# Layer 0's attention mask: predicated copies into two kept buffers, in place of a multiply and an add

## What was changed

Two SBUF buffers `kept` are filled once by GpSimd with `masked`. In layer 0 VectorE then copies scores from PSUM into them only where `keep`, read as 32-bit integers, is not zero; the other elements stay as they are. The reduction and the subtraction read `kept` and the subtraction writes S. The addition of `masked` is gone. VectorE waits for the two fillings ahead of its first attention pass. Layer 1 computes as before.

```diff
+        kept = sb("kept", [P, 2, UNIT, WIN])
...
             power(0, 0)
             power(1, 1)
+            pool.wait_ge(loaded["masked"], 16)
+            for b in range(2):
+                pool.tensor_copy(kept[:, b, :, :], masked[:, :].rearrange("p (u k) -> p u k", u=1)
+                                 .broadcast_to([P, UNIT, WIN])).then_inc(kept_ready, 1)
             pool.wait_ge(loaded["bo0"], 16)
...
                     if layer == 0:
-                        m = keep[rows, :].rearrange("p (x k) -> p x k", x=1).broadcast_to([WIN, UNIT, WIN])
+                        m = keep[rows, :].bitcast(U32).rearrange("p (x k) -> p x k", x=1)
+                        ins = dve.copy_predicated(kept[rows, q % 2, :, :], m.broadcast_to([WIN, UNIT, WIN]), src)
                     else:
...
-                    ins = dve.tensor_tensor(dst, src, m, ALU.mult if layer == 0 else ALU.add)
+                        ins = dve.tensor_tensor(dst.rearrange("p (h i) k -> p h i k", i=HT),
+                                                src.rearrange("p (h i) k -> p h i k", i=HT), m, ALU.add)
...
-                if layer == 0:
-                    settle()
-                    m = masked[:, :].rearrange("p (u k) -> p u k", u=1).broadcast_to([P, UNIT, WIN])
-                    step(dve.tensor_tensor(s, s, m, ALU.add))
-                settle()
-                step(dve.tensor_reduce(rowmax[:, :], s, AX.X, ALU.max))
+                source = kept[:, q % 2, :, :] if layer == 0 else s
+                settle()
+                step(dve.tensor_reduce(rowmax[:, :], source, AX.X, ALU.max))
                 settle()
                 m = rowmax[:, :].rearrange("p (u k) -> p u k", k=1).broadcast_to([P, UNIT, WIN])
-                dve.tensor_tensor(s, s, m, ALU.subtract).then_inc(shifted, 1)
+                dve.tensor_tensor(s, source, m, ALU.subtract).then_inc(shifted, 1)
...
-            dve.wait_ge(loaded["masked"], 16)
+            dve.wait_ge(kept_ready, 2)
```

More of the change, by code:

```diff
@@ L30 @@
 F32R = mybir.dt.float32r
+U32 = mybir.dt.uint32
 P = 128
@@ L269, in build @@
         consts = sem("consts")
+        kept_ready = sem("kept_ready")
         ones_ready = sem("ones_ready")
@@ L1286, in softmax_shift @@
                             .broadcast_to([WIN, 4, HT, WIN])
-                        src = src.rearrange("p (h i) k -> p h i k", i=HT)
-                        dst = dst.rearrange("p (h i) k -> p h i k", i=HT)
-                    ins = dve.tensor_tensor(dst, src, m, ALU.mult if layer == 0 else ALU.add)
+                        ins = dve.tensor_tensor(dst.rearrange("p (h i) k -> p h i k", i=HT),
+                                                src.rearrange("p (h i) k -> p h i k", i=HT), m, ALU.add)
                     if g < GROUPS - 1:
```

## The computation

```python
# layer 0
logits = einsum('bqhd,bkhd->bhqk', q, k) / sqrt(D_HEAD)
causal = triu(ones((s, s)), k=1)
logits = where(causal, NEG_MASK, logits)          # NEG_MASK = -100000.0
scores = softmax(logits, axis=-1)
attn = einsum('bhqk,bkhd->bqhd', scores, v)
...
# layer 1
scores = einsum('bqhd,bkhd->bhqk', Q, K) / scale + alibi
```

## The kernel as it stood

| | |
|---|---|
| time, median of 3 runs | 303.2 us (303.0 to 303.5) |
| the profiled execution | 302.9 us, span 301.0 us |
| TensorE matmul busy | 286.2 us, 95% of the span |
| VectorE busy | 219.5 us, 73% |
| ScalarE busy | 162.4 us, 54% |
| GpSimd busy | 97.8 us, 33% |
| chain that ended last | TensorE 82%, VectorE 9%, ScalarE 3% |

### One profiled run, no edit

How to read it: one execution, slowest core, us unless ns; L and a number is a source line. 1 busy time by engine, 2 the same in 40 slices (tenths; PEclk the granted TensorE clock), 3 DMA queues, 4 the chain that set the end, 5 groups by cost and what they waited for, 6 DMA issues and landing times.

```text
span 301.0 us, 7849 instructions
## 1 busy us (share of the span) xinstructions
PE 286.2 (95%) x3374; PEld 239.1 (79%) x3374; DVE 219.5 (73%) x436; ACT 162.4 (54%) x287; POOL 97.8 (33%) x108
## 2 busy tenths in 40 slices
PE   8999999999999999999989999999999999999932
PEld 6788788689898788898868888788889878878921
DVE  0059789999669888960598599999835859868293
ACT  1028773865644366746458544675754535786141
POOL 3010430217334103535152350020733320859313
PEclk9999999999999999999999999999999999999985
DMA  6999500000000000400570000000000000001102
GB/s 185 294 391 413 209 3 2 2 2 1 2 4 0 0 2 3 143 2 2 158 297 0 0 3 1 2 2 2 2 0 4 0 2 2 0 3 37 37 0 70
DMA packets 9282, 17.19 MB, mean 57 GB/s; under 512 B 1441, under 2 KB 6945, under 8 KB 8737
## 3 DMA queue, kind: packets, MB, share of 16 engines
q1 hardware_dynamic: 9248, 16.71, 15.8%
HBM read 15.66 MB, written 1.05 MB: 56 GB/s over the span
## 4 chain that ended last, share of the span: by engine, by line
PE 82%; DVE 9%; ACT 3%; issue 2%; SPq 2%; DMA 1%; POOL 0%; DVEq 0%; ACTq 0%
PE banks L516 45%; PE banks L584 5%; PE dslot L618 5%; PE dslot L630 5%; PE dslot L619 5%; PE dslot L562 5%; PE dslot L702 3%; PE dslot L652 2%; PE dslot L691 2%; PE banks L492 2%; DVE work L1289 2%; SPq L330 2%; DMA early<-patches_dram 1%; DVE pt L1323 1%; DVE xn L1125 1%
## 5 line engine op out<-in xcount | busy, mean ns | idle before, releaser
L516 PE MATMUL banks<-xt,wqkv 128*128 128x512 f32 x384 | 91.7, 394 | 0.8 <-ACT ot_hi L884 0.6
L516 PEld LDWEIGHTS banks<-xt,wqkv 128*128 128x128 f32 x384 | 71.6, 188 | 17.5 <-ACT ot_hi L884 1.1
L516 PE MATMUL banks<-wqkv,xt 128*128 128x512 f32 x192 | 50.9, 403 | 0.0
L1323 DVE STREAM_TRANSPOSE pt<-work 32x512 f32<-32x512 f32 x64 | 45.0, 703 | 1.2
L516 PEld LDWEIGHTS banks<-wqkv,xt 128*128 128x128 f32 x192 | 35.0, 188 | 8.1
L418 POOL TENSOR_TENSOR ot_lo<-early,ot_hi 128x512 fp32r<-128x512 f32 x16 | 20.5, 1303 | 63.6 <-ACT ot_hi L884 63.6
L418 POOL TENSOR_TENSOR ot_lo<-ot_full,ot_hi 128x512 fp32r<-128x512 f32 x14 | 17.9, 1303 | 55.3 <-ACT ot_hi L884 55.3
L1289 DVE TENSOR_TENSOR work<-dslot,alibi 32x512 f32<-32x512 f32 x32 | 22.0, 687 | 14.6 <-PE dslot L562 13.7
L619 PE MATMUL dslot<-wo_lo,ot_hi 128*128 128x256 f32 x128 | 30.4, 279 | 0.0
L1289 DVE TENSOR_TENSOR work<-dslot,keep 32x512 f32<-32x512 f32 x32 | 22.0, 687 | 7.7 <-PE dslot L562 6.8
L364 POOL TENSOR_TENSOR rstd<-veps,mhalf 128x4 f32<-128x4 f32 (+1 forms) x9 | 9.5, 1054 | 54.3 <-DVE veps L1116 54.3
(11 more groups left out here) (127 smaller groups left out, 507.9 us busy)
## 6 DMA issues: line engine op xcount, KB each, us to landing
work<-wqkv_dram SPq DMA_DIRECT2D x6, 512.0 KB, 10.0
early<-wqkv_dram SPq DMA_DIRECT2D x6, 512.0 KB, 5.1
ot<-w_dram SPq DMA_DIRECT2D x2, 1024.0 KB, 14.5
early<-patches_dram SPq DMA_DIRECT2D x2, 768.0 KB, 8.1
wo<-wo_dram SPq DMA_DIRECT2D x1, 1024.0 KB, 15.4
early<-wo_dram SPq DMA_DIRECT2D x1, 1024.0 KB, 9.4
early<-tok_w_dram SPq DMA_DIRECT2D x6, 128.0 KB, 2.7
early<-patches_dram SPq DMA_DIRECT2D x6, 128.0 KB, 2.8
```

Of the source, the lines that this page charges most:

```text
L516: mm = pe.matmul(out, lhsT(a, k), rhs(b, k), start=((k, a, b) == terms[0]), stop=((k, a, b) == terms[-1]))
L1323: last = dve.transpose(pt[rows, q % 2, :, near], S[rows, q % 2, :, :])
```

## Expected

The prediction took TensorE to bound the kernel in layer 0, with VectorE's 5.6 us relief nearly all off the path. Half of a 0.6 us stall recovered gave 303.2 - 0.3 = 302.9 us, range 302.1 to 304.4 us.

## On the chip

Run time stayed within half a per cent, down by 0.35%.

The changed kernel took 302.38 us (median of 20 runs, 301.44 to 303.48) and the kernel before, on the same chips, 303.31 us (median of 20 runs, 302.72 to 304.19). The ratio is 0.9965, with a 95% interval of 0.9956 to 0.9975: 0.9 us faster. The profiled execution has a span of 300.6 us.

What follows compares the result with a forecast made beforehand.

Steps and rivals of the forecast that it cites:

- TensorE bounds the kernel and VectorE is nearly all off its path: Layer 0, both passes: TensorE runs almost without a gap; VectorE's 5.6 us relief is nearly all off the path.
- What can come back is the stall that ends with ScalarE's evictions: First pass, second unit: ScalarE's conversion at 55.05 us starts up to 1.4 us sooner, out of the evictions' way.
- The size of the stall, 0.6 us, of which half comes back: TensorE's one softmax stall in layer 0, a bank not yet evicted by ScalarE: 0.6 us, half counted recovered, 0.3 us.
- The price of a predicated copy, taken as that of a multiplication: Layer 0 masking on VectorE: 32 predicated copies estimated at the price of the multiplications they replace, 687 ns each.
- The feared copy that costs 0.5 us more: Layer 0 masking: dearer copies make a pass's last transposes 5.2 us later, kernel 306 us or more; slower by over 0.2%: 0.21.
- Nothing needs GpSimd's bias addition soon: GpSimd's two 128x512 fillings go ahead of its bias addition, which starts at 35.62 us and is not needed soon.

## Review

### Why the prediction was right on where, and short on how much

**Main cause.** The changed kernel is 0.9 us faster (302.38 against 303.31 us, ratio 0.9965) because the first two units (groups of four heads) of layer 0's first pass reach their exponentials sooner. Each saves 0.53 us of VectorE work. ScalarE's exponential of the second unit, the 1.9 us conversion of `w2` behind it and the bank evictions behind that all run 1.06 us sooner against TensorE's work, and a stall, in which TensorE waits for those banks, shrinks by 1.05 us. With the new masking in these two units alone the kernel was as fast as with it in all eight (302.25 us, beside 303.46 us for the kernel before); with it in the other six alone nothing moved (303.41 against 303.46 us).

The forecast was 302.9 us, 0.3 us faster, and the largest chance, 0.46, stood on a time within 0.2% of before. The place of the gain was right. Its size was three times the forecast, and only the width of the range, 302.1 to 304.4 us, took in the 302.38 us.

**TensorE bounds the kernel and VectorE is nearly all off its path.** Right. Masking got 3.9 us shorter and the kernel 0.9 us; the other 3 us of the relief vanished in slack.

**What can come back is the stall that ends with ScalarE's evictions, since the conversion starts sooner.** Right, and shown. The long conversion is not needed for such a stall, which the prediction did not name: with the conversion moved out of the way and the old mask kept, the kernel gained only 0.3 us (303.12 against 303.46 us, not clear of noise), as VectorE's lateness stopped TensorE again at the third unit, for 0.56 us. With the conversion moved and the new masking in that third unit alone, it took 302.14 against 303.52 us.

**The size of the stall, 0.6 us, of which half comes back.** This is the step that failed. The 0.6 us is the idle time of the matmul rows, in which ends are modelled, and of one wait only. The weight loads (PEld) of the same stretch waited twice in the kernel before, 1.6 us together, and once in the changed kernel, 0.4 us:

```profile
57.48 1.23 PEld L516 LDWEIGHTS banks<-xt,wqkv 128*128 128x128 f32 x6 [0.54 <-ACT work L867]
59.79 2.36 PEld L516 LDWEIGHTS banks<-xt,wqkv 128*128 128x128 f32 x11 [1.08 <-ACT ot_hi L884]
```

```profile
59.53 2.60 PEld L523 LDWEIGHTS banks<-xt,wqkv 128*128 128x128 f32 x12 [0.40 <-ACT ot_hi L891]
```

The Trainium skill, page "Perfetto Trace Analysis", section "Identifying the Most-Contended Engine", calls the busy share of the matmul row not a good measure of how close TensorE is to its roofline, because pipelined matmuls look smaller in the trace, and points to the achieved share of peak work and the busy share of the weight loads instead. Two kinds of row differ for this one stall too: 0.65 us idle in the matmul rows and 1.6 us in the weight loads. Neither is the time that was lost.

From the start of one group of matmuls to the start of a later one, the loss is plain. The first scores and the second unit's product with the values start 28.23 us apart before, 27.18 us apart after, and 26.93 us apart with the conversion moved in the changed kernel, where neither kind of row waits for a bank there. So 1.30 us was lost there, and 0.25 us still is. The second half of the step, half of it back, was a discount without a row behind it. The chain from the first scores to the conversion holds two of the eight additions and no slack on VectorE, so all of its saving arrives as long as the stall is longer; it was. Two additions of 0.72 us with their gaps, less eight times 0.05 us for the dearer copies, are 1.0 us. From the 303.31 us of the kernel before, that gives 302.3 us.

**The price of a predicated copy, taken as that of a multiplication.** Nearly right: 740 ns against 687 ns for the same 32 x 512 elements from PSUM. The difference took 0.4 us from the 1.4 us that the two additions would have given. The feared copy that costs 0.5 us more, and with it the 306 us, did not come.

**Nothing needs GpSimd's bias addition soon.** Right: it started at 39.01 us in place of 35.62, and no TensorE wait appeared behind it. VectorE's split of `w1` beside the fillings took 2.74 us in place of 2.29 us, but VectorE still waited 0.84 us for the first scores after it, so that cost nothing.

### What to carry to other kernels

Saving time on an engine that is off the path is worth what the nearest in-order chain makes of it. Find the stall it can reach, count which of the shortened instructions lie ahead of it, and take the smaller of their saving and the stall. Measure the stall from start to start of the matmul groups: here that gave 1.30 us, the idle time of matmuls with modelled ends 0.65 us, and that of the weight loads 1.6 us. A long instruction behind a late exponential in ScalarE's order adds to the harm of the lateness: TensorE lost 1.30 us with the 1.9 us conversion there, and 0.56 us, one unit later, with it moved away. So moving it away helps less than its length while the lateness itself is left.

### What the runs showed of the hardware that was not expected

A predicated copy with a 32-bit mask in SBUF and the data in PSUM took 723 to 765 ns for 32 x 512 elements (median 740, 32 times). It was no faster where GpSimd was idle: the four at 101.74 us, in the second pass, took 3.04 us together, and the four at 39.41 us, beside GpSimd's additions, 3.06 us. An addition or multiplication of the same shape took 687 ns. The Trainium skill, page "VectorE: DVE Perf Modes", section "The TRN2 errata — SBUF-src ops pay a fixed extra latency per instruction", has (N+151)/0.96 ns for an fp32 `tensor_tensor` addition, 691 ns at 512 elements. The trace agrees for the removed additions of 128 x 512 (mean 696 ns). The multiplications, which read PSUM, took nearly the same (687 ns), and the predicated copy took some 50 ns more than either.

The two GpSimd fillings are the same instruction, and one took 616 ns and the other 2681 ns. The groups of the kernel after that touch `kept` (duration in ns: least, median, most):

```profile
L454 POOL COPY kept<-masked x2: 616/1648/2681, 35.8 to 36.4; 128x512 f32<-128x512 f32 x2
```

GpSimd's fillings and VectorE's split of `w1` beside them (start us, duration us):

```profile
35.80 3.24 POOL L454 COPY kept<-masked 128x512 f32<-128x512 f32 x2
35.82 2.74 DVE L1229 TENSOR_TENSOR w<-ot,w 128x2048 fp32r<-128x2048 f32 x1 [1.07 <-ACT w L1025]
```

The first filling was under way when the split started, and the split took 0.45 us longer than before. The second filling started in the split and ended at 39.04 us, 0.5 us after the split's end at 38.56 us: it looks as if it stood still until then. The split in the kernel before, and then in the kernel with the old mask and the conversion moved, which has no fillings:

```profile
35.02 2.29 DVE L1222 TENSOR_TENSOR w<-ot,w 128x2048 fp32r<-128x2048 f32 x1 [1.06 <-ACT w L1018]
```

```profile
36.02 2.88 DVE L1223 TENSOR_TENSOR w<-ot,w 128x2048 fp32r<-128x2048 f32 x1 [1.07 <-ACT w L1019]
```

So it is not the filling as such that lengthens the split. In the kernel before, GpSimd's first bias addition started at 35.62 us, 0.6 us into the split; the split took 2.29 us, and one of the additions 2280 ns where the median of them is 738 ns. In the kernel without fillings where the additions started together with the split, at 36.02 us, the split took 2.88 us. The Trainium skill, page "SBUF — State Buffer", section "Who interferes with whom", says that a VectorE instruction with two SBUF inputs contends with a GpSimd instruction that reads SBUF, and that the order of issue decides which of two is blocked; these rows agree. In all six kernels with the fillings the split took 2.73 to 2.74 us. The comparison without them rests on one profiled execution each way, and no run was made for this alone.
